# Attention on one core: value matmuls issued for three or four key tiles at a time instead of two

## The edit

The value matmuls of a head were issued in eight groups of two key tiles: after steps 2, 4, ..., 14 and after step 0 of the next head. They are now issued in five groups: tiles 0 to 2 after step 3, 3 to 5 after step 6, 6 to 8 after step 9, 9 to 11 after step 12, and 12 to 15 after step 0 of the next head. The last head, which takes one tile after each step, stays as it was, but for the group of head 30 that falls in its step 0.

```diff
+VALUES_AT = {3: (0, 1, 2), 6: (3, 4, 5), 9: (6, 7, 8), 12: (9, 10, 11)}
+VALUES_LAST = (12, 13, 14, 15)
...
                 if t == 0 and h >= 1:
-                    values(h - 1, TT - 2)
-                    values(h - 1, TT - 1)
+                    for tp in VALUES_LAST:
+                        values(h - 1, tp)
                 if h < LAST:
-                    if t % 2 == 0 and t >= 2:
-                        values(h, t - 2)
-                        values(h, t - 1)
+                    for tp in VALUES_AT.get(t, ()):
+                        values(h, tp)
                 elif t >= 1:
                     values(h, t - 1)
```

## The computation

```python
xn = _layernorm(x, axis=-1)                     # x: 1 x 2048 x 1024, float32
# attention, 32 heads of 32 columns
scores = jnp.einsum('bhqd,bhkd->bhqk', q, k) * scale
probs = jax.nn.softmax(scores, axis=-1)
ctx = jnp.einsum('bhqk,bhkd->bhqd', probs, v)
...
# beside it a gated low-rank mixture: z = xn A^T, gated, times B
x = x + attention(xn) + ffn(xn)
```

## The kernel as it stood

| | |
|---|---|
| median of 3 runs | 2616.61 us (2616.28 to 2617.17) |
| the profiled execution | 2617.83 us, span 2615.8 us |
| mean granted TensorE clock | 0.984 |
| busy, share of the span | PE 98%, DVE 58%, ACT 47%, POOL 61% |
| L789 / L800 score matmuls | 2048 each |
| L800 weight load (PEld), mean | 194 ns |
| L907 exponentials, mean of one | 623 ns |
| L921 maxima, mean of one | 681 ns |
| L747 GpSimd adds, mean of one | 4660 ns |

### Profiler output for the unedited kernel

The page is one execution under the profiler, slowest core; times in us unless marked ns, Lnnn a source line. Parts: engine busy times, 40 slices in busy tenths (PEclk is TensorE's granted clock), DMA queues, the critical chain, the costliest instruction groups (busy, mean ns, idle before and its releaser), DMA issues. The chain is left out here.

```text
span 2615.8 us, 34875 instructions
## 1 busy us (share of the span) xinstructions
PE 2553.2 (98%) x13032; PEld 1655.5 (63%) x13032; DVE 1511.7 (58%) x2522; ACT 1216.7 (47%) x2299; POOL 1603.8 (61%) x529
## 2 busy tenths in 40 slices
PE   7999999999989999999999999999999999969999
PEld 6788888777745555555555555555555555428887
DVE  8511111111188888887888887888878888522231
ACT  2211111111006666666666666666666666650000
POOL 0110011110009999999999999999999999942111
PEclk9999999999959999999999999999999999989999
DMA  4233334121256778778787787787787787523332
GB/s 153 89 121 120 120 117 133 56 72 64 87 143 123 152 159 167 148 162 166 146 166 158 154 166 152 155 170 151 157 169 150 159 167 152 120 97 107 112 113 95
DMA packets 168168, 351.01 MB, mean 134 GB/s; under 512 B 89632, under 2 KB 114720, under 8 KB 137376
## 3 DMA queue, kind: packets, MB, share of 16 engines
q0 software_dynamic: 22320, 162.54, 32.2%
q1 hardware_dynamic: 145712, 186.70, 25.0%
HBM read 122.44 MB, written 63.69 MB: 71 GB/s over the span
## 5 line engine op out<-in xcount | busy, mean ns | idle before, releaser
L921 DVE TENSOR_REDUCE part_max<-ps_b 128x1 f32<-128x512 f32 x2048 | 1252.6, 681 | 276.1 <-PE ps_b L800 276.0
L747 POOL TENSOR_TENSOR psum_p<-psum_p,probs 128x2048 f32<-128x2048 f32 x254 | 1183.6, 4660 | 51.5 <-ACT probs L907 40.1
L907 ACT ACTIVATE probs<-ps_b 128x512 f32<-128x512 f32 x1924 | 971.7, 623 | 350.1 <-PE ps_b L789 348.0
L800 PE MATMUL ps_b<-kp,qp 96*128 96x512 f32 x2048 | 831.4, 413 | 14.5 <-DMA qp<-qk_scr 14.3
L789 PE MATMUL ps_b<-qp,kp 97*128 97x512 f32 x2048 | 840.1, 413 | 5.2 <-ACT probs L907 5.1
L789 PEld LDWEIGHTS ps_b<-qp,kp 97*128 97x128 f32 x2048 | 384.7, 189 | 348.1 <-issue 208.2
L816 PE MATMUL ps_b<-probs,vh 128*32 128x512 f32 x3848 | 468.4, 600 | 0.0
L800 PEld LDWEIGHTS ps_b<-kp,qp 96*128 96x128 f32 x2048 | 397.5, 194 | 101.4 <-DVE part_max L921 38.7
L236 POOL TENSOR_TENSOR wlo<-wraw,whi 128x1024 fp32r<-128x1024 f32 x29 | 69.4, 2395 | 613.2 <-ACT whi L339 613.2
L265 PE MATMUL ps_a<-xhi,whi 128*128 128x512 f32 (+1 forms) x928 | 370.7, 399 | 1.1 <-DVE elo L428 0.9
L265 PE MATMUL ps_a<-xlo,whi 128*128 128x512 f32 (+1 forms) x928 | 367.6, 396 | 0.0
(11 more groups left out here) (79 smaller groups left out, 1159.8 us busy)
## 6 DMA issues: line engine op xcount, KB each, us to landing
psum_q<-probs POOLq DMA_DIRECT2D x155, 1024.0 KB, 7.7
kp<-qk_scr SPq DMA_DIRECT2D x96, 256.0 KB, 4.1
qp<-qk_scr SPq DMA_DIRECT2D x96, 256.0 KB, 7.9
qk_scr<-ehi SPq DMA_DIRECT2D x16, 1024.0 KB, 3.9
qk_scr<-elo SPq DMA_DIRECT2D x16, 1024.0 KB, 6.7
wraw<-wcat SPq DMA_DIRECT2D x29, 512.5 KB, 7.5
craw<-cz_scr SPq DMA_DIRECT2D x16, 768.0 KB, 5.0
stage<-x SPq DMA_DIRECT2D x16, 512.0 KB, 3.8
```

Of the source, the lines that this page charges most:

```text
L747: pool.tensor_tensor(acc[:, :], first[:, :], tile(h, t)[:, :], ALU.add).then_inc(pool_done, 1)
L800: pe.matmul(ps[:, ring_bank(u), :], qp[s][0:PACK, tn * P:(tn + 1) * P], kp[s][0:PACK, b * NQ:(b + 1) * NQ], start=True, stop=True).then_in ...
L907: act.activation(tile(h, t)[:, b * NQ:(b + 1) * NQ], ps[:, n % ST_BANKS, :], ACT.Exp, scale=SCALE).then_inc(exp_done, 1)
L921: dve.tensor_reduce(part_max[hn % 2][:, tn, b:b + 1], ps[:, ring_bank(u), :], AX_X, ALU.max) \
```

## On the chip

Slower: a run takes 1.4% more time than it did.

The changed kernel took 2652.68 us (median of 4 runs, 2651.2 to 2654.44) against 2616.45 us for the one before on the same chip: 36.2 us more, a ratio of 1.0138 with a 95% interval of 1.0122 to 1.0154. Its profiled execution took 2651.62 us, with a span of 2649.6 us, 33.8 us more than the span before.

A forecast was written before the change was run, and what follows sets the result against it. TensorE's gapless stream was taken to bound the attention. Added bank waits of 2.4 us a head, less 0.5 us lost already and 0.9 us saved, gave about +1.0 us, +30 us in all: 2645 us, range 2618 to 2665.

The forecast's parts named there:

- What binds: In the attention: TensorE runs without gaps, its stream repeating every 48.4 us or so; whatever lengthens it counts in full.
- What is removed: Around groups of value matmuls: a changeover costs 0.30 us; three groups fewer save 0.9 us a head, 28 us in all.
- What is added: In longer score stretches: bank waits of 0.3 us per twelve, 0.9 plus 0.2 us for sixteen, 2.4 us a head.
- What was lost already: In the old stretches of eight: bank waits of 0.5 us a head, subtracted from the added loss.
- The sum: Over a head: 1.9 us net added loss against 0.9 us saved, about +1.0 us, +30 us in all.
- The way to the other side: In stretches of twelve: banks free soon enough, only the sixteen costs, about 2598 us, GpSimd limiting; chance of faster 0.14.

## Afterwards

### Why the prediction was right

The forecast was 2645 us (2618 to 2665), slower; measured were 2652.68 us. The main cause of the outcome is that TensorE, in the longer stretches of score matmuls, has to wait for VectorE to free one of its four PSUM banks. The changed kernel loses 1.96 us a head in this way and the one before 0.16 us, which is shown by what each gained a head when the maxima were taken over half the columns. (Heads are compared between 1000 and 1830 us, where the granted clock was 1.00 in all kernels.) With those short maxima the regrouping is 21.8 us faster, and not 36.2 us slower.

**What binds.** The forecast was that TensorE's stream sets a head's length, so that its waits count in full. This held: a head went from 48.38 to 49.37 us, and the 31 heads together account for 33.2 us of the 33.8 us between the profiled spans. GpSimd's wait of 1.33 us, though, was put down to TensorE directly; its row names ScalarE's exponentials as what ended it.

**What is removed.** It was put at 0.30 us for a changeover, three fewer in a head, 0.9 us. With the bank waits taken away the regrouping saved 0.81 us a head, 0.27 each. The saving is real, and a little smaller than the rows suggested. (The Trainium skill, "TensorEngine Tiling (Array Packing)", section "Key Properties", says that changing the tiling mode drains TensorE. The value matmuls write 32 columns of the array and the scores 128, and the trace fits it: the last plain score matmul ahead of a group and the first one behind it stood 2.51 us apart, for matmuls worth 1.74 us and a usual distance of 0.47 us. That the 0.30 us left over are such a drain was not tested.)

**What is added.** The forecast was 0.3 us for each of four stretches of twelve score blocks and 1.1 us for the stretch of sixteen with its transpose, 2.4 us in all (2.3 by the rounded terms). The traces show 0.29 us for a stretch of twelve (5.80 us from its first plain score matmul to the value group, 5.51 with short maxima) and 0.88 us for that of sixteen (8.37 against 7.49 us). That makes 2.04 us, and 1.96 us by the difference of the heads. The mechanism was right; the sixteen was put too high by 0.2 us.

**What was lost already.** Of all terms this one was off by the largest share: 0.5 us a head was read from the view of waits (5.2 us in ten heads), and 0.16 us was measured, all of it in the stretch of eight with the transposed maxima. The view counts the time that the weight-loading side of TensorE stands idle. A load that comes 0.3 us late holds up its matmul by less (by 0.13 us at the end of a stretch of twelve, where the distance went from 0.47 to 0.60 us), since the matmul ahead of it is still running. In the changed kernel as well, 39.6 us of such waits in 9.1 heads, 4.3 us each, stand against 1.96 us really lost.

**The sum.** It came out closer than its terms: 1.9 - 0.9 = +1.0 us a head was forecast, and 1.80 - 0.81 = +0.99 us came. The loss that was added stood 0.4 us too high and the loss subtracted from it 0.3 us too high, and that these cancelled was luck. The forecast time lay 28.4 us above the one before and the measured one 36.2 us. Of the 7.8 us between, 2.6 us were rounded away from 31 x 1.0 us; 2.5 us came in single heads, above all the second, and were in no term; 0.6 us lie outside the 31 heads; and 2.4 us are what the medians differ by more than the two profiled spans. Against them stand 0.3 us by which 31 x 0.99 us is less than 31 x 1.0.

**The way to the other side.** It was said that with shorter hand-overs the stretches of twelve would run without waiting, and the time would be about 2598 us. They did wait: ahead of the eleventh and the twelfth matmul the distance went from 0.47 us to 0.54 and 0.60 us, the last of them VectorE's pace. The 2598 us also do not follow from the forecast's own terms: 1.1 us for the sixteen, less 0.5 us lost already and 0.9 us saved, is -0.3 us a head, about 2607 us. GpSimd was named as a bound: it was idle 1.33 us a head before, which leaves about 47.1 us in a head, and with the short maxima the changed kernel's head came down to 47.41 us, with GpSimd still idle for ScalarE's exponentials 3.3 us in 9.5 heads. So the head came near that bound; whether it would have gone lower without GpSimd was not measured.

### What to carry to other kernels

When one engine produces faster than another consumes (here a block every 0.47 us against 0.61), the work that lies between two bursts is what lets the consumer catch up. Before making bursts longer to save switches, work out from the two rates and the number of buffers at which block the producer catches its own tail. Here, with four banks, the rates give the tenth, and the first longer distance was seen ahead of the eleventh. So eight in a row were free, or cost 0.16 us with the transposed maxima among them; twelve lost 0.29 us and sixteen 0.9 us, for 0.27 us saved by each switch. Judge it by the distance of the starts of the same instruction, as the busy share does not move; and take the idle time of the weight loads as a sign of waits, not as their price. When an experiment also changes the start of a stage, compare its repeats behind the start: over all 31 heads, the shorter maxima seemed to save 0.27 us a head in the kernel before, and 0.11 us of that was the first head alone, with its higher clock.

### What the runs showed that was not expected

- The prologue of the attention is bound by VectorE's maxima: halving their columns brought the first transposed maxima from 773.8 to 755.4 us in the kernel before, with no change of the work on TensorE. A score matmul started every 0.59 us there with the full maxima (71 in 42.1 us) and every 0.35 us with the short ones (72 in 25.3 us). The granted clock of TensorE between 735 and 755 us was 0.50, the lower of its two levels, in the first case, and 0.98 in the second. Even at the lower level score matmuls in the kernel before started 0.43 us apart (779.48 and 779.91 us), so with full maxima it was not the clock that set the pace of 0.59 us.
- In the attention the short maxima took VectorE's mean from 681 to 423 ns. The gain in the heads was still only 0.16 us each with the old grouping, since VectorE was not what bound them.
- A score matmul that waited for its bank has a record of 0.50 us and not 0.40, which marks the waiting ones at a glance, as do the first ones behind a group of value matmuls.
